# Four transformer blocks on two sequences at a time: the feed-forward split by sequence, values' transposes reordered, dummy transposes in the last group

## The diff under test

- `up` takes one sequence (128 columns) at a time, in two pieces: tiles 0 to 3 in one bank, tile 4 in another. The counts of `fc1_done` and `gelu_ready` follow.
- TensorE does a group's feed-forward at the end of that group: `up(g, 0)` stands ahead of the transpose of the second norm of sequence 1, then `down(g, 0)`, `up(g, 1)` and `flip_max(N, 0)`; `down` of sequence 1 stands behind `scores` of sequence 1 of the next group.
- ScalarE computes the gelus of a group at that group's end, for each sequence.
- VectorE subtracts the maxima of sequence 0 from the queries ahead of all four maxima of sequence 1, and the residual and statistics of sequence 0 stand ahead of those maxima too. In the groups ahead of the last layer's, the transposes of the values and of sequence 1 stand behind the residual, the division and the norm of the present group.
- `hold` adds 43 transposes of the identity matrix in the last group. Their results are not used.

```diff
@@ -24,7 +24,7 @@
 FCM = [128, 128, 128, 128, 64]
-FC_PIECES = ((0, 2), (2, 4), (4, 5))
+FC_PIECES = ((0, 4), (4, 5))
 FP = len(FC_PIECES)
@@ -80,9 +80,9 @@
 BANK = {
-    "F0": 0, "F1": 1, "F2": 2, "M0": 0, "M1": 1, "MT0": 3, "MT1": 2, "O0": 3, "O1": 3, "T10": 0, "T11": 1,
+    "F00": 0, "F01": 1, "F10": 2, "F11": 1, "M0": 0, "M1": 1, "MT0": 3, "MT1": 2, "O0": 3, "O1": 3, "T10": 0, "T11": 1,
     "QKV0": 0, "QKV1": 1, "OD0": 2, "PJ0": 2, "OD1": 2, "PJ1": 2, "XQ0": 0, "XK0": 1, "XQ1": 0, "XK1": 1,
-    "VX0": 0, "VX1": 1, "T20": 3, "T21": 2,
+    "VX0": 0, "VX1": 1, "T20": 3, "T21": 2, "HOLD": 0,
     "SH00": 2, "SH01": 3, "SH10": 0, "SH11": 1, "SH20": 0, "SH21": 0, "SH30": 0, "SH31": 0,
@@ -103,7 +103,7 @@
     "proj_done": GB, "proj_gated": GB, "x_attn": GB,
-    "fc1_done": FP, "gelu_ready": FP, "fc2_done": GB, "mlp_gated": GB, "x_mlp": GB,
+    "fc1_done": GB * FP, "gelu_ready": GB * FP, "fc2_done": GB, "mlp_gated": GB, "x_mlp": GB,
     "hn_sq": GB, "hn_sum": GB, "hn_floor": GB, "hn_log": GB, "hn_guess": GB, "hn_step": 2 * GB, "hn_root": GB, "hn_rs": GB,
@@ -256,7 +256,7 @@
                     eng.wait_ge(setup["h2_ones"], 1)
-                need(eng, "fc1_done", g - 1, FP - 1)
+                need(eng, "fc1_done", g - 1, b * FP + FP - 1)
 
@@ -541,18 +541,18 @@
 
-            def gelus(g, pieces):
-                if not ok(g):
-                    return
-                need(eng, "fc2_done", g - 1, GB - 1)
+            def gelus(g, b):
+                if not ok(g):
+                    return
+                need(eng, "fc2_done", g - 1, b)
                 if g == 0:
                     eng.wait_ge(setup["ones"], 4 * GB + 2)
-                for piece in pieces:
+                for piece in range(FP):
                     t0, t1 = FC_PIECES[piece]
-                    need(eng, "fc1_done", g, piece)
+                    need(eng, "fc1_done", g, b * FP + piece)
                     m = FCM[t0]
-                    eng.activation(gelu[0:m, t0:t1, :].rearrange("p t n -> p (t n)"),
-                                   bank_of(f"F{piece}")[0:m, 0:(t1 - t0) * GT], GELU[layer_of(g)])\
+                    src = bank_of(f"F{b}{piece}")[0:m, 0:(t1 - t0) * TOK].rearrange("p (t n) -> p t n", n=TOK)
+                    eng.activation(gelu[0:m, t0:t1, b * TOK:(b + 1) * TOK], src, GELU[layer_of(g)])\
                        .then_inc(S["gelu_ready"], 1)
@@ -572,7 +572,6 @@
                 P, N = g - 1, g + 1
-                gelus(P, (0, 1, 2))
                 if g:
@@ -596,15 +595,16 @@
                 queries(N, 0)
-                mixed_values(N, 0)
                 copy_oT(g, 1)
                 queries(N, 1)
+                mixed_values(N, 0)
+                modulated(g, 1)
                 mixed_values(N, 1)
-                modulated(g, 1)
                 for l, s in SLOT_GATES.get(g, ()):
...
                 first_use("gelu_table", g, GELU[layer_of(g)])
-            gelus(NG - 1, range(FP))
+                for b in range(GB):
+                    gelus(g, b)
 
@@ -848,14 +848,13 @@
                 P, N = g - 1, g + 1
-                maxima_of(g, 1, (0, 1))
                 shift_queries(g, 0)
-                maxima_of(g, 1, (2, 3))
+                residual(P, 1, 0)
+                statistics(N, 0, 0)
+                maxima_of(g, 1, (0, 1, 2, 3))
                 if g == 0:
...
                     keep_mods(1, 1)
-                residual(P, 1, 0)
-                statistics(N, 0, 0)
                 residual(P, 1, 1)
@@ -869,17 +868,18 @@
                     scale_heads(N, b)
-                for b in range(GB):
-                    turn(N, b)
-                    turn_values(N, b)
+                turn(N, 0)
                 residual(g, 0, 0)
...
                 normalise(g, 1, 0)
+                turn_values(N, 0)
                 keys(N, 1)
+                turn(N, 1)
                 residual(g, 0, 1)
                 statistics(g, 1, 1)
+                turn_values(N, 1)
                 maxima_of(N, 0, (0,))
@@ -900,7 +900,7 @@
                 return {
-                    "F0": ("gelu_ready", 0), "F1": ("gelu_ready", 1), "F2": ("gelu_ready", 2),
+                    "F00": ("gelu_ready", 0), "F01": ("gelu_ready", 1), "F10": ("gelu_ready", 2), "F11": ("gelu_ready", 3),
                     "M0": ("mlp_gated", 0), "M1": ("mlp_gated", 1), "MT0": ("shifted", 0), "MT1": ("shifted", 1),
@@ -910,7 +910,7 @@
                 i = BANK[use]
-                if i in holder:
+                if i in holder and holder[i][0] != "HOLD":
                     before, of = holder[i]
@@ -946,6 +946,14 @@
                 ins.then_inc(setup["gates_done"], 1)
+
+            def hold(g, count):
+
+                if g < NG - 1:
+                    return
+                bank = take("HOLD", g)
+                for _ in range(count):
+                    eng.transpose(bank[:, 0:TOK], ident[:, :], ident[:, :])
 
@@ -1065,21 +1075,19 @@
 
-            def up(g, pieces):
-                if not ok(g):
-                    return
+            def up(g, b):
                 l = layer_of(g)
                 eng.wait_ge(setup[f"w_up{l}"], 32)
-                for b in range(GB):
-                    need(eng, f"h2_ready{b}", g, 1)
-                for piece in pieces:
+                need(eng, f"h2_ready{b}", g, 1)
+                tok = slice(b * TOK, (b + 1) * TOK)
+                for piece in range(FP):
                     t0, t1 = FC_PIECES[piece]
-                    bank = take(f"F{piece}", g)
+                    bank = take(f"F{b}{piece}", g)
                     for T in range(t0, t1):
                         cols = slice(W_F1 + T * 128, W_F1 + T * 128 + FCM[T])
-                        o = bank[0:FCM[T], (T - t0) * GT:(T - t0 + 1) * GT]
-                        eng.matmul(o, w_h[l][:, cols], h2T[:, :], start=True, stop=False)
-                        ins = eng.matmul(o, w_h_rem[l][:, cols], h2T_rem[:, :], start=False, stop=True)
+                        o = bank[0:FCM[T], (T - t0) * TOK:(T - t0 + 1) * TOK]
+                        eng.matmul(o, w_h[l][:, cols], h2T[:, tok], start=True, stop=False)
+                        ins = eng.matmul(o, w_h_rem[l][:, cols], h2T_rem[:, tok], start=False, stop=True)
                     ins.then_inc(S["fc1_done"], 1)
@@ -1089,7 +1097,7 @@
                 for T in range(FCT):
-                    need(eng, "gelu_ready", g, T // 2)
+                    need(eng, "gelu_ready", g, b * FP + T // 4)
                     k = 128 if T < FCT - 1 else FCM[T] + 1
@@ -1108,18 +1116,15 @@
             scores(0, 0)
+            flip_max(0, 0)
             for g in range(NG):
...
                     shifts_of(1, 1)
-                up(P, (0, 1))
                 scores(g, 1)
...
                     gates_of(1, 0)
-                up(P, (2,))
-                flip_max(g, 0)
-                down(P, 0)
                 down(P, 1)
@@ -1132,26 +1137,34 @@
                 flip_rows(N, 0, 1)
+                hold(g, 5)
                 o_to_tokens(g, 0)
                 queries_keys_values(N, 0)
+                hold(g, 9)
                 flip_o(g, 0)
                 queries_keys_values(N, 1)
+                hold(g, 7)
                 project(g, 0)
...
                 turn_heads(N, 0)
-                turn_values(N, 0)
+                hold(g, 5)
                 o_to_tokens(g, 1)
                 turn_heads(N, 1)
-                turn_values(N, 1)
+                hold(g, 9)
                 flip_o(g, 1)
+                turn_values(N, 0)
+                hold(g, 8)
                 project(g, 1)
...
                 scores(N, 0)
+                turn_values(N, 1)
                 for l, s in SLOT_GATES.get(g, ()):
                     gates_of(l, s)
+                up(g, 0)
                 flip_rows(g, 1, 1)
-            up(NG - 1, range(FP))
-            down(NG - 1, 0)
+                down(g, 0)
+                up(g, 1)
+                flip_max(N, 0)
             down(NG - 1, 1)
```

## The computation

```python
mod = silu(c) @ ada_w + ada_b            # shift, scale, gate for attention and for the feed-forward
h   = norm(x) * (1 + scale_a) + shift_a
q, k, v = heads(h @ qkv_w + qkv_b)       # 16 heads of 9; layer 0 also norms q and k
o   = softmax(q @ k.T / 3) @ v
x   = x + gate_a * (o @ proj_w + proj_b)
h2  = norm(x) * (1 + scale_f) + shift_f
x   = x + gate_f * (gelu(h2 @ fc1_w + fc1_b) @ fc2_w + fc2_b)   # hidden 576
```

```python
# layer 3: qkv reshaped (n, t, 3, H, DH), heads mixed inside each token
attn = softmax(einsum('nthd,ntkd->nthk', q * scale, k), axis=-1)
out  = einsum('nthk,ntkd->nthd', attn, v)
```

## Baseline

| what | value |
|---|---|
| time, median of 3 runs | 324.2 us (322.15 to 324.31) |
| profiled execution, its own time | 323.08 us |
| span of its slowest core | 321.5 us (cores 311.3 to 321.5) |
| TensorE (PE) busy, of the span | 253.6 us (79%) |
| VectorE (DVE) busy | 160.8 us (50%) |
| ScalarE (ACT) busy | 122.7 us (38%) |
| chain that ended last | PE 56%, DVE 19%, issue 13%, ACT 7% |
| mean granted TensorE clock, cores | 0.882 to 0.908 of full |

### Profiler output for the unedited kernel

The page is one execution under the profiler, slowest core; times in us unless marked ns, Lnnn a source line. Parts: engine busy times, 40 slices in busy tenths (PEclk is TensorE's granted clock), DMA queues, the critical chain, the costliest instruction groups (busy, mean ns, idle before and its releaser), DMA issues.

```text
span 321.5 us, 7935 instructions; the slowest of 8 cores (311.3 to 321.5 us)
## 1 busy us (share of the span) xinstructions
PE 253.6 (79%) x2512; PEld 191.3 (59%) x2512; DVE 160.8 (50%) x462; ACT 122.7 (38%) x292; POOL 30.3 (9%) x70
## 2 busy tenths in 40 slices
PE   6297988486998899889979998888569884696556
PEld 6255865365866586668557756675357643584344
DVE  5846662754826472647364526473553535541321
ACT  1014035522463346344734353446123361234221
POOL 5700010022101010101000101010000100000000
PEclk9759779769999999999999869999657897799859
DMA  2676510000000000000000000000000000000000
GB/s 41 197 176 174 151 52 3 0 2 1 3 3 0 2 3 0 2 3 3 0 2 3 2 1 2 0 3 2 0 2 2 2 0 2 0 3 20 1 0 19
DMA packets 7089, 7.10 MB, mean 22 GB/s; under 512 B 1253, under 2 KB 5890, under 8 KB 7050
## 3 DMA queue, kind: packets, MB, share of 16 engines
q1 hardware_dynamic: 5930, 6.31, 7.6%
q10 hardware_dynamic: 1120, 0.30, 0.4%
HBM read 6.31 MB, written 0.29 MB: 21 GB/s over the span
## 4 chain that ended last, share of the span: by engine, by line
PE 56%; DVE 19%; issue 13%; ACT 7%; DVEq 2%; DMA 1%; ACTq 1%; POOLq 0%; POOL 0%; SPq 0%
PE E_bank L1081 7%; PE S_bank L1003 7%; PE E_bank L1082 6%; PE S_bank L1025 5%; PE E_bank L967 4%; PE E_bank L947 4%; PE E_bank L968 4%; PE E_bank L1094 3%; PE E_bank L978 3%; PE E_bank L1040 3%; DVE normed L692 3%; DVE max_pad L775 2%; PE E_bank L1065 2%; DVE x L813 2%; DVE stats L668 2%
## 5 line engine op out<-in xcount | busy, mean ns | idle before, releaser
L775 DVE TENSOR_REDUCE max_pad<-S_bank 128x4 f32<-128x512 f32 x64 | 41.5, 682 | 37.2 <-PE S_bank L1003 37.2
L522 ACT ACTIVATE probs<-S_bank 128x512 f32<-128x512 f32 x64 | 34.5, 597 | 38.2 <-PE S_bank L1025 38.2
L375 POOL TENSOR_TENSOR rstd<-var,neg_half 128x1 f32<-128x1 f32 x32 | 17.5, 548 | 275.7 <-DVE var L682 202.8
L1081 PE MATMUL E_bank<-h2T,w_h 128*128 128x256 f32 (+1 forms) x80 | 28.6, 443 | 9.7 <-DVE h2T L704 9.7
L554 ACT ACTIVATE gelu<-E_bank 128x512 f32<-128x512 f32 (+1 forms) x24 | 12.6, 524 | 50.3 <-PE E_bank L1082 50.3
L810 DVE TENSOR_TENSOR gated<-E_bank,gates 128x144 f32<-128x144 f32 x32 | 9.7, 303 | 41.0 <-PE E_bank L1066 31.7
L1025 PE MATMUL S_bank<-qT,kT 32*128 32x128 f32 x512 | 24.1, 299 | 5.5 <-DVE qT L783 5.4
L1082 PE MATMUL E_bank<-h2T_rem,w_h_rem 128*128 128x256 f32 (+1 forms) x80 | 26.7, 419 | 0.0
L1025 PEld LDWEIGHTS S_bank<-qT,kT 32*128 32x128 f32 x512 | 20.7, 197 | 8.8 <-issue 7.7
L1081 PEld LDWEIGHTS E_bank<-h2T,w_h 128*128 128x128 f32 (+1 forms) x80 | 15.2, 207 | 14.9 <-issue 12.1
L1003 PE MATMUL S_bank<-kT,qT 32*128 32x128 f32 x512 | 22.8, 321 | 0.0
(11 more groups left out here) (123 smaller groups left out, 419.1 us busy)
## 6 DMA issues: line engine op xcount, KB each, us to landing
w_ada<-in_ada SPq DMA_DIRECT2D x3, 432.0 KB
w_f<-in_f_w SPq DMA_DIRECT2D x4, 288.0 KB
w_h<-in_h_w SPq DMA_DIRECT2D x4, 288.0 KB
w_h<-in_h_w SPq DMA_DIRECT2D x4, 216.0 KB
x<-in_x ACTq DMA_DIRECT2D x2, 144.0 KB, 6.6
w_ada<-in_ada SPq DMA_DIRECT2D x1, 288.0 KB
w_o<-in_o_w SPq DMA_DIRECT2D x4, 72.0 KB
out_x<-x SPq DMA_DIRECT2D x4, 72.0 KB, 1.6
```

The lines of the kernel that those rows point to most:

```text
L375: eng.tensor_tensor(rstd[i][:, b:b + 1], var[i][:, b:b + 1], neg_half[:, 0:1], ALU.pow)\
L522: eng.activation(probs[b][:, j, :], S_bank[j][:, :], ACT.Exp, scale=float(HD) ** -0.5)\
L775: eng.tensor_reduce(max_pad[b][:, :].rearrange("p (c r) -> p c r", c=CH)[:, :, j * ROWS + MAX_ROW], S_bank[j][:, :].rearrange("p (c k) -> ...
L1081: eng.matmul(o, w_h[l][:, cols], h2T[:, :], start=True, stop=False)
```

## A guess before measuring

It took TensorE to bound ordinary groups only in part, working also under VectorE's maxima. Savings of 2 (ordinary groups), 2.5 (two groups ahead of the last layer's) and 4.7 (tail) made 9.2, cut to 8 for new waits: 316 us, range 310.5 to 322.5.

## Measured

New time over old: 1.038, so slower.

The kernel after the change takes 337.3 us (median of 4 runs, 335.02 to 338.23) against 324.25 us before: a ratio of 1.038, with an interval of 1.029 to 1.048. It is slower by about 13 us, where the forecast was faster by 8. The profiled execution took 335.02 us; its cores span 323.6 to 333.5 us.

What follows compares the result with a forecast made beforehand.

Steps and rivals of the forecast that it cites:

- An ordinary group saves 0.3 us, six of them 2: Ordinary groups: filled 1.22 us wait and earlier query shift, less split cost and new wait, save 0.3 us each, 2 in all.
- the new wait on the maxima: Ordinary groups: only half a down-projection stays behind the maxima, so most of the filled 1.22 us wait becomes a new one.
- the clock as the way to lose: New wait lowers granted clock: 2 us in each of eight groups gives back 16, 332 us; slower by over 1% 0.08.
- The query shift moved ahead of the maxima gives 0.5 us: Ordinary groups: VectorE's query shift, moved ahead of the maxima, gives perhaps 0.5 us.
- The split costs 0.2 us a group: Up-projection: 40 instructions of 128 columns need 4.6 to 4.8 us against 4.5, plus 0.2 us a group.
- Each of the two groups ahead of the last layer's saves 1.3 us: There, three of six transposes no longer delay VectorE's residual and division: about 1.3 us each, 2.5 in all.
- The end gives 4.7 us: Last group's tail: 4.6 us left behind 309.92 in place of 8.8, plus the dummy transposes' net gain: 4.7 us.
- The dummy transposes give 1 us by the clock and cost 0.5: Last group: 43 dummy transposes keep the clock up, perhaps 1 us, less 0.5 by which they hold real work up.

## Review

### Why the prediction was wrong

The kernel became slower, 337.3 us against 324.25 (ratio 1.038), because the new order of the ordinary groups leaves TensorE with too little to do while VectorE takes the maxima of sequence 1, and TensorE's granted clock falls to half at each such gap or just behind it and mostly stays there for 7 to 10 us. The share of the clock is shown: with 24 dummy transposes in the gap of every group the kernel took 314.4 us, 22.9 less by the medians and 20 by the ratios to the kernel before, though the maxima came no earlier after the scores. With the same dummy transposes at another place it took 348.9 us. By step:

- An ordinary group saves 0.3 us, six of them 2. This is the step that failed. Three ordinary groups in a row took 109.4 us in place of 96.5, 4.3 us more each. The forecast saw the new wait on the maxima, and named the clock as the way to lose, at 2 us a group and 332 us, with 0.08 for ending slower by over 1%; but its sum took the wait at its own length. With the gap filled the three groups took 97.7 us at full clock, so the low clock cost 11.8 us, 3.9 a group. Nor would the step have held at full clock: where the clock was full before, the three took 93.9 us, so the order and the split cost 1.3 us a group instead of saving 0.3.
- The query shift moved ahead of the maxima gives 0.5 us. It came with the residual and the statistics moved ahead of the maxima as well, which the forecast did not price. The maxima started 2.90 us after the scores did, 1.57 us later than with the residual behind them; that one move put back alone brought the kernel to 320.6 us. So the wait was made by two things: 2.8 us of TensorE's work moved out from under the maxima (the last tile of the up-projection 1.0, the transposes of the maxima 0.5, half a down-projection 1.3), and 1.6 us of VectorE's work moved in front of them.
- The split costs 0.2 us a group. The two halves took 4.9 us (112.59 to 115.05, and 116.82 to 119.28, in one group) against 4.6 for the whole before: right in kind. With the order of the ordinary groups put back but the split kept, the kernel took 310.3 us, so the split is no cause of the loss.
- Each of the two groups ahead of the last layer's saves 1.3 us. From the first query transpose to the next scores of sequence 0 it was 9.6 us before and 7.4 after, in both of them (223.72 to 233.31 and 263.69 to 273.28 before, 247.60 to 255.04 and 283.42 to 290.86 after): 2.2 us saved in each. The mechanism was right, the size small. The forecast counted three of the six transposes as out of the way, but ahead of the first residual it is four: the gating started 3.6 us after the first transpose before (263.69 to 267.29) and 1.2 after (283.42 to 284.65).
- The end gives 4.7 us: 4.2 by the split, 0.5 by the dummy transposes. From the start of the last output projection to the last residual it went from 16.1 to 11.8 us, 4.3 saved. The path left behind sequence 0's half took 4.6 us (from the up-projection of sequence 1 at 326.02 to the end of the down-projection at 330.65), as forecast. That the parts were right was luck in one respect: with the order of the ordinary groups put back and no dummy transposes at all, this stretch took 14.9 us (296.44 to 311.38) against 11.8 with them, because sequence 0's half then ran at the low clock. The split gains its 4 us there only with the clock up.
- The dummy transposes give 1 us by the clock and cost 0.5. They were worth about 5 us, measured with the order of the ordinary groups put back (315.2 us without, 310.3 with them; 5.2 us in the median core's last group). The forecast counted only the first matmuls of the up-projection as slow. Without the dummy transposes both output projections of the last group (0.82 us for the first pair in place of 0.48) and the weighted values between them (1.93 in place of 1.08) ran at the low clock as well.
- Not seen at all: in the first group the transpose of the maxima of sequence 0 was put ahead of the scores of sequence 1. TensorE now waits 3.10 us for those maxima. The scores of sequence 1 began 9.6 us after those of sequence 0 instead of 4.0, and the transposes of the next group's norm 19.5 us after them instead of 17.1: 2.4 us lost once. It was not tried alone.

The Trainium skill, on the page "TensorE: Matmul & The Clock Gate", section "A second HAM failure mode: psum-queue depth-cycling", describes another kernel (bf16, 512 columns) whose TensorE "micro-idles between MM groups frequently enough that HAM oscillates", and puts the loss of throughput down to the fall and return of the clock between bursts (HAM is its name for the clock gate). This case's traces agree: the granted clock from 100 to 210 us was 0.86 to 0.89 on the cores with an idle gap of 1.14 us and stretched scores in each group, and 1.00 on every core once they were filled.

What stays open: what the order costs at full clock (1.3 us a group together with the split, of which the split's own 0.3 is the only part measured), whether 24 transposes are the right number, and how short a gap would be harmless. No run tried other numbers; with the residual and statistics put back behind the maxima, which makes the wait shorter, the clock still fell in some groups and not in others.

### What to carry to other kernels

Work that looks movable may be what hides another engine's chain: before moving TensorE's work out from between two steps that share a bank, add up what stays there against the reader's time (here 1.5 us of TensorE's work against 2.5 us for the four maxima and 1.6 us put in front of them). A wait of TensorE is priced by its length and by the clock after it. Where the granted clock is full before, the second can be the larger: here the low clock took 3.9 us a group, and the order and the split together 1.3. A batch of dummy transposes put exactly into the gap tells the two apart, with the same batch elsewhere as the control. Changes with several parts should be timed part by part: here the order of groups 0 to 6 cost 27 us by the medians (337.3 against 310.3; 23 by the ratios) and all other parts together gained 11 to 13.

### What the runs showed of the hardware that was not expected

- Small gaps matter. An idle time of 1.14 us, followed by 1.8 us in which the shifted scores came in pairs, each waiting for a maximum, was followed in each ordinary group by 7 to 10 us, on most cores, at the lower of the clock's two levels (1.2 GHz; the transposes of the maxima took 1.11 us in place of 0.66, 32 score matmuls 2.09 in place of 1.17). With the maxima 1.57 us earlier the granted clock from 100 to 210 us rose from between 0.86 and 0.89 to between 0.93 and 0.98 on the cores; with the gap filled it was 1.00.
- TensorE was busy 100.1 of 110 us there at a clock of 0.86; before, with 96.7 us busy, it had 0.97, and with the gap filled 102.7 us and 1.00. So the busy share does not tell a full clock from a low one. In the low stretch from 162 to 172 us TensorE was busy all 10 us.
- The 43 dummy transposes in the last group took 5.8 us of TensorE's time in six batches (0.77, 1.15, 0.93, 0.76, 1.15 and 1.04 in the changed kernel). They lifted the granted clock from 285 to 308 us from 0.63 to 1.00 on the slowest cores and saved about 5 us.
